# One phase for the message stage and the dense product of layer 0, and unrolled projections, in a four-layer GNN kernel

### Which function is being tuned?

```
messages = x[src] @ W.T + b                      # one row per edge
out      = segment_sum(messages * agg_weight, dst)
x        = layernorm(x + out)
```

### What was edited?

1. `zeros` shrinks from 128 x 6400 to 128 x 1280 values. One DMA still zeroes a whole window, but its source is the small tile read five times, so its contiguous pieces are 2,560 bytes instead of 12,800.
2. ACT issues the first 8 windows of zeroing at the start of setup, ahead of its loads of `tile_src`; the other 49 it issues in the blocks phase, ahead of the loads of blocks. The 57 at the end of setup are gone, so setup no longer waits for them.
3. The phases p0 and split are gone. Their work stands in the blocks phase: PE transposes and projects the windows of x ahead of everything else; DVE copies the transposes out of PSUM and makes the messages behind its computation of places and ahead of the 104 batches, split five windows at a time; SP stores the messages in ten DMAs ahead of its loads of keys; POOL gathers the carried ones between its ramps and the scatters. ACT has no part in it. The pieces of the carried windows are made behind the 104 batches.
4. In p1, p2 and p3 the loops are written out with constant addresses: PE transposes straight from the sources, the staging copies of POOL and DVE are gone, and the semaphores of the staging with them.

`ZERO_BLOCKS` is 10, `ZEROED_EARLY` 8 and `PART` 5; the split of five windows works on 128 x 640 values.

```diff
@@ setup
-    zeros = ...sbuf_tensor("zeros", [P, WINDOWS * P], BF16)
+    mem.zeros = zeros = ...sbuf_tensor("zeros", [P, ZERO_BLOCKS, P], BF16)
             def _(act):
+                act.wait_ge(zeros_made, 1)
+                for w in range(ZEROED_EARLY):
+                    zero_window(act, mem, w).then_inc(mem.zeroed, 16)
                 whole = PAIR_TILES // P
...
-                act.wait_ge(zeros_made, 1)
-                for w in range(ALL_WINDOWS):
-                    act.dma_start(block_window(mem, w), zeros[:].rearrange("p (k r) -> p k r", r=P)
-                                  ).then_inc(mem.zeroed, 16)
+def zero_window(eng, mem, w):
+    shape = [P, WINDOWS // ZERO_BLOCKS, ZERO_BLOCKS, P]
+    return eng.dma_start(block_window(mem, w).rearrange("p (a k) r -> p a k r", k=ZERO_BLOCKS),
+                         mem.zeros[:].unsqueeze(1).broadcast_to(shape))
@@ phase_project (p1, p2, p3)
+                def turn(w):
+                    if w >= 2:
+                        pe.wait_ge(copied, before + w - 1)
+                    for j, source in enumerate(sources):
+                        last = nc.tensor.transpose(turned[w % 2][:, j, :], source[:, w, :], mem.ident[:])
+                    last.then_inc(transposed, 1)
...
+                turn(0)
+                for w in range(1, WINDOWS):
+                    turn(w)
+                    multiply(w - 1)
+                multiply(WINDOWS - 1)
@@ phase_blocks, SP (ahead of the loads of keys)
+                for n in range(WINDOWS // PART):
+                    sp.wait_ge(message_made, PART * (n + 1))
+                    sp.dma_start(by_window(mem.message_rows[...]), message[:, n % 2]).then_inc(stored[n % 2], 16)
@@ phase_blocks, DVE (behind the places, ahead of the batches)
+                copy_turned(0)
+                for n in range(WINDOWS // PART):
+                    if n >= 2:
+                        dve.wait_ge(stored[n % 2], 16 * (n // 2))
+                    for i in range(PART):
+                        w = n * PART + i
+                        if w + 1 < WINDOWS:
+                            copy_turned(w + 1)
+                        dve.wait_ge(message_summed, w + 1)
+                        nc.vector.scalar_tensor_tensor(message[:, n % 2, i, :], message_ps[w % 2], mem.agg[:], mem.b0[:],
+                                                       ALU.mult, ALU.add).then_inc(message_made, 1)
+                    dve.wait_ge(message_made, PART * (n + 1))
+                    done = split_pieces(...)
@@ phase_blocks, POOL
+                for n in range(2):
+                    pool.wait_ge(stored[n], 16 * ((WINDOWS // PART + 1 - n) // 2))
+                for c in range(CARRY):
+                    pool.indirect_dma_start(carried[:, c, :], None, mem.message_rows, ...)
                 pool.wait_ge(mem.zeroed, 16 * ALL_WINDOWS)
@@ phase_blocks, ACT
+                for w in range(ZEROED_EARLY, ALL_WINDOWS):
+                    zero_window(act, mem, w).then_inc(mem.zeroed, 16)
@@ phase_blocks, PE
+                turn_x(0)
+                for w in range(1, WINDOWS):
+                    turn_x(w)
+                    project(w - 1)
+                project(WINDOWS - 1)
                 pe.wait_ge(made, 1)
```

More of the change, by code:

```diff
@@ L402, in phase_project @@
         with nc.Block() as block:
[L403 to L412, removed]
@@ L424, in turn, with multiply @@
                     last.then_inc(transposed, 1)
-                def multiply(w, s):
+                def multiply(w):
                     pe.wait_ge(copied, before + w + 1)
-                    pe.wait_ge(sums_free, before + w + 1)
+                    if w >= 2:
+                        pe.wait_ge(sums_free, before + w - 1)
                     for k, (j, weight) in enumerate(products):
-                        last = nc.tensor.matmul(sums[s][:], mem.xt[:, s, j, :], weight,
+                        last = nc.tensor.matmul(sums[w % 2][:], mem.xt[:, w % 2, j, :], weight,
@@ L431, in multiply @@
                                                 start=(k == 0), stop=(k == len(products) - 1))
                     last.then_inc(summed, 1)
[L435 to L442, removed]
+                pe.wait_ge(prepared, call)
@@ L444, in _ @@
+                turn(0)
[3 more added lines that the diff above has]
+                multiply(WINDOWS - 1)
             @block.scalar
             def _(act):
[L446 to L452, removed]
+                for w in range(WINDOWS):
+                    act.wait_ge(transposed, before + w + 1)
+                    if w >= 2:
+                        act.wait_ge(summed, before + w - 1)
+                    nc.scalar.activation(mem.xt[:, w % 2, 0:len(sources), :], turned[w % 2][:],
+                                         ACT.Copy).then_inc(copied, 1)
@@ L454, in _ @@
             @block.vector
             def _(dve):
[L456 to L469, removed]
                 if prepare:
@@ L473, in _ @@
                 dve.sem_inc(prepared, 1)
[L474 to L480, removed]
-                    finish_pass(i)
-                finish_pass(passes - 1)
+                for w in range(WINDOWS):
+                    dve.wait_ge(summed, before + w + 1)
+                    finish(dve, w, sums[w % 2]).then_inc(sums_free, 1)
 CHUNK = 10
@@ L639, in phase_blocks @@
         before = sb("before", [P, PAIR_TILES], I32)
[L640 removed]
+        row_f = count
         part_f = sb("part_f", [P, PAIR_TILES])
@@ L720, in _ @@
                                             ALU.bitwise_xor).then_inc(counted, 1)
+                dve.wait_ge(carried_in, 16 * CARRY)
+                done = split_pieces(nc, dve, [pieces[:, WINDOWS:ALL_WINDOWS, k, :] for k in range(PIECES)],
+                                    carried[:], rest[:, 0:CARRY, :], link, done)
+                dve.sem_inc(message_made, 1)
                 for j, w in enumerate(order):
```

90 lines of the change are left out of this document (40 added, 50 removed).

### Where does the old version spend its time?

The page is one execution under the profiler, slowest core; times in us unless marked ns, Lnnn a source line. Parts: engine busy times, 40 slices in busy tenths (PEclk is TensorE's granted clock), DMA queues, the critical chain, the costliest instruction groups (busy, mean ns, idle before and its releaser), DMA issues. The chain is left out here.

```text
span 4867.7 us, 91404 instructions
## 1 busy us (share of the span) xinstructions
PE 3424.7 (70%) x30194; PEld 2902.9 (60%) x30195; DVE 2602.4 (53%) x5663; ACT 1662.6 (34%) x3760; POOL 1865.1 (38%) x1956
## 2 busy tenths in 40 slices
PE   0021002888887359999999647984599999999995
PEld 0021001887777338888888536873277777777774
DVE  3058998665555670000000161106588888888888
ACT  0021000444433145000000020003188888888885
POOL 1027777777770000000000000001276666666663
PEclk9998556999999779999999878997799999999998
DMA  9935333333333223333333226980344444444444
GB/s 348 430 118 165 122 121 102 122 124 119 115 110 109 54 89 114 130 111 113 123 111 111 94 68 213 317 284 2 99 136 135 135 133 135 135 133 135 133 136 100
DMA packets 342863, 679.40 MB, mean 140 GB/s; under 512 B 67077, under 2 KB 269103, under 8 KB 313311
## 3 DMA queue, kind: packets, MB, share of 16 engines
q1 hardware_dynamic: 251982, 369.70, 23.9%
q10 hardware_dynamic: 19186, 187.67, 10.0%
q0 software_dynamic: 71456, 118.57, 9.3%
HBM read 536.86 MB, written 138.88 MB: 139 GB/s over the span
## 5 line engine op out<-in xcount | busy, mean ns | idle before, releaser
L937 PE MATMUL s1n_sums_ps<-weigh_pieces,s1n_blocks 128*128 128x258 bf16 x8550 | 972.8, 276 | 139.0 <-DVEq L1523 129.8
L1311 POOL DMA_INDIRECT s_rows<-b_rows,step_src x888 | 904.8, 1019 | 398.3 <-issue 237.3
L937 PEld LDWEIGHTS s1n_sums_ps<-weigh_pieces,s1n_blocks 128*128 128x128 bf16 x8550 | 839.6, 98 | 272.0 <-DVEq L1523 132.2
L740 POOL DMA_INDIRECT blocks<-b_value,b_place x831 | 848.3, 1021 | 271.2 <-issue 251.8
L800 PE MATMUL b_sums_ps<-m_pieces,b_turned 128*128 128x128 bf16 x8550 | 488.8, 220 | 363.7 <-DVE x_one L729 363.7
L800 PEld LDWEIGHTS b_sums_ps<-m_pieces,b_turned 128*128 128x128 bf16 x8550 | 481.8, 98 | 363.8 <-issue 363.8
L773 ACT ACTIVATE b_turned<-b_turned_ps 128x1024 bf16<-128x1024 bf16 x399 | 336.3, 954 | 977.0 <-PE b_turned_ps L787 787.6
L729 DVE TENSOR_TENSOR x_one<-x_one,b_sums_ps 128x512 f32<-128x512 f32 (+1 forms) x741 | 478.0, 668 | 330.7 <-PE b_sums_ps L800 330.7
L451 ACT ACTIVATE xt<-p_turned 128x128 f32<-128x128 f32 (+2 forms) x200 | 68.7, 356 | 1401.1 <-PE p_turned L423 1400.7
L1426 PE MATMUL s_z_ps<-l_nodes,l_acc 128*128 x1776 | 500.8, 405 | 44.3
L1411 PE MATMUL s_z_ps<-w,s_edge 128*128 128x256 f32 x1776 | 468.4, 386 | 74.3 <-issue 42.0
(11 more groups left out here) (219 smaller groups left out, 4405.3 us busy)
## 6 DMA issues: line engine op xcount, KB each, us to landing
blocks<-zeros ACTq DMA_DIRECT2D x57, 1600.0 KB, 38.5
b_blocks<-blocks ACTq DMA_DIRECT2D x57, 1600.0 KB
s1n_blocks<-blocks SPq DMA_DIRECT2D x57, 1600.0 KB, 6.8
s_blocks<-blocks SPq DMA_DIRECT2D x57, 1600.0 KB, 8.2
s_edge<-edge_attr SPq DMA_DIRECT2D x888, 64.0 KB, 2.0
b_keys<-key_rows SPq DMA_DIRECT2D x104, 512.0 KB, 3.8
s_rows<-b_rows,step_src POOLq DMA_INDIRECT x888, 2.8
blocks<-b_value,b_place POOLq DMA_INDIRECT x831
```

Of the source, the lines that this page charges most:

```text
L740: pool.indirect_dma_start(flat, bass.IndirectOffsetOnAxis(ap=place[:, t:t + 1], axis=0), value[:, t:t + 1], None).then_inc(placed[b % 4], 16)
L937: last = nc.tensor.matmul(sums_ps[j % SUM_SLOTS][:], blocks[:, j % BLOCK_SLOTS, k, :], pieces[:, k, e, :], start=(k == 0 and e == 0), stop ...
L1311: pool.indirect_dma_start(rows[:, u, :], None, mem.b_rows, bass.IndirectOffsetOnAxis(ap=mem.step_src[:, STEPS * g + u:STEPS * g + u + 1], ...
```

### How long did it take before?

| | |
|---|---|
| time, median of 3 | 4871.45 us |
| profiled execution: its time / its span | 4869.53 / 4867.7 us |
| busy: PE / DVE / POOL / ACT | 70% / 53% / 38% / 34% of the span |
| mean DMA rate | 140 GB/s |
| setup | 0 to 231 us |
| projection p0 | 231 to 302 us |
| split of the messages | 302 to 336 us |
| blocks and dense product of layer 0 | 336 to 1631 us |
| layers 1 to 3 | 1631 us to the end |

### What was expected?

Layer 0 was bounded by DMA zeroing, then POOL's scatters, then a 165 us tail; p1 to p3 were serial stages. Layer 0's -17 and the projections' -12 gave -29, so 4842 us, range 4808 to 4870.

### Faster or slower?

The edit saved 0.87% of the run time.

The changed kernel takes 4828.9 us, median of 4 runs (4828.0 to 4831.6), beside 4872.4 for the kernel before in the same sitting (4868.1 to 4873.7): a ratio of 0.9913, 95% interval 0.9896 to 0.993. That is 43.5 us less by the medians, with an interval of 34 to 51; the forecast was 29 less. The two profiled executions differ by 37.9 us (spans 4867.7 and 4829.8), and it is these that are taken apart here.

The account below looks back on a forecast made before the run.

Parts of the forecast that it names:

- The main claim on layer 0: Layer 0: the 127 us setup gives back are spent before the first scatter, at 364 instead of 366; in all -17.
- the size of the projections: p1 to p3: written out without staging and loop ends, they gain 12 us, bounds 3 and 15.
- That caps the gain: p1 to p3: PE's idle time of 7, 4.9 and 2.9 us limits the gain to 14.8 us.
- The pace of counting: Blocks phase: while zeroing runs, each batch waits for its load of keys, 5.1 us; 29 batches counted by its end.
- The line through two packet sizes: Zeroing: 9.5 ns fixed and 0.0364 ns a byte, so 103 ns for 2,560 bytes and 4.11 us a window.
- that rival: Zeroing: DRAM reads or writes capped near 358 GB/s, 4.58 us a window, 4870 us, no change; chance 0.03.
- The scatter stage: Layer 0, POOL's 831 scatters: 1086 us long, with some 29 batches counted ahead.
- Starving messages: Blocks phase: message stores take turns with 476 ns packets, 20 us each; nothing counted ahead, 4834 us; chance 0.11.
- The slow zeroing: Blocks phase: small pieces make windows dearer, over 0.2% slower from 4.76 us a window, 4933 at the high end; chance 0.07.
- Setup held to 130: Setup ends at 130 us, scatter starts at 390, 4868 us, no change; chance 0.12.
- whole rows would be faster: Zeroing keeps 12,800-byte packets: setup ends at 90, a window costs 3.81 us, total 4811 us; chance 0.15.
- counting ahead: Layer 0's scatters: 28 batches counted before the first scatter save 0.51 us each, -14.5 us of POOL.

Follow-up runs that it names:

- whole rows alone: The changed kernel with ZERO_BLOCKS 50, so zeroing pieces of 12,800 bytes, and three scratch tiles sharing the keys' space: 4805.9 us, ratio 0.9849.

### Why was the prediction right, and where it was not?

**Right.** The direction, the range (4808 to 4870), and the shape: zeros ready at 7.6 (7.5); DMA idle from 62 to 104 (61 to 104); the place chain at 117.4 (116); splits of messages done at 210.7 (209); first scatter at 357.1 (364); the tail from last scatter to the end of layer 0's products 165.0, unchanged, as expected. The main claim on layer 0 held: what setup gives back (123 us, 127 in the forecast) is spent before the first scatter, which moves 9. That the scatter lands within 7 us of the forecast is in part luck: setup and the keys were off in opposite directions, as told below. Layer 0 was forecast at 17, and the run with the old projections measures 18, though the profiled executions show 11.

**Wrong: the size of the projections,** -12 with a cap of 14.8 against 23.7 in the trace and 24 to 29 in two runs. The step that failed is "That caps the gain": I took PE's busy record for its work. In the steady part of p1, PE is recorded busy for 1.09 us a window (34.97 for 32) where the changed kernel needs 1.00 in all. The better bound comes from repeating rows: the period of two windows, 2.48 us, against twice the shorter gap, 2.00. That gives up to 12 us for p1, and 11.4 were measured. This term was 11.7 short; layer 0 gave 6 less than forecast in the trace, and 3.2 lie in stages between: together the 8.9 from -29 to -37.9. The two terms missed in opposite directions, so the sum is nearer than its parts.

**Wrong inside layer 0, with errors that met.** The wait for `tile_src` brought the key step to 68.9, 31.6 us later, not 26.6; setup ended at 107.6, not 104. The pace of counting was 5.8 us, not 5.1, and 22 batches were ahead, not 28; with them went only 25 loads at 1.14 us, 28 us of transfers for the forecast's 39, which brought the first scatter forward. And a window cost less than the 4.11 us I took: with zeroes alone 407 GB/s, and 1,600 KB are 1.638 MB, so 4.03 us:

```profile
DMA packets 2927, 7.33 MB, mean 407 GB/s; under 512 B 64, under 2 KB 64, under 8 KB 2927
```

The line through two packet sizes was 2% high. The Trainium skill (DMA: Bandwidth & Descriptors, Why small descriptors are slow) led to an estimate of 3.93, 2.5% low. The Trainium skill's limit of about 358 GB/s for a core (DMA: Bandwidth & Descriptors, Specifications) does not show with this one core at work: this row and the 431 GB/s of whole rows lie above it, and that rival is refuted. The scatter stage was forecast at 1086 and took 1097.9: nine of the twelve are the 11 ns for each scatter, which no row of before could tell, and the other three the six batches that were not ahead.

**The rivals.** Starving messages came true with whole rows alone, where they cost some 14 us and held back keys that would have cost more. The slow zeroing, which decided from 4.60 us, did not happen. Setup held to 130 did not happen, but its argument did: what stands behind the zeroes, `carry_rows` or `key_rows`, is what the run with `tile_src` ahead then waited for. That whole rows would be faster was a rival at 4811, and it was true of another kernel: built, it gives a ratio of 0.9849, which is 4799 beside the 4872 of the kernel before above.

**What I did not ask.** The working had both numbers, -14.5 for counting ahead and 1.27 for each of its loads, 31 loads: 39 us of transfers for 14.5 of POOL. I put them in one formula and did not set them side by side. Measured, it is 28 for 11. Holding the keys back would have been the better kernel, by 8 us at the last scatter and 11 by the ratios, which is at the edge of what can be told.

### What carries over to other kernels?

Where every DMA engine is full until a certain point, order what stands in front of it by what the path needs, not by what is ready: here keys fetched early held the first scatter by 19 us to give 11, and messages that starved cost some 14 us while the first scatter still gained 42. A load that some engine needs goes ahead of bulk zeroes in its queue (this order gave 25 us), and bulk transfers keep their large pieces (0.2 us on each of 49 windows here). For a chain of PE, ACT and PE with a loop around it, read the bound from the period between like rows, since the busy share hides a part of what is to be gained: the forecast's cap of 14.8 us stood where 23.7 were.

### What did the runs show of the hardware that I had not expected?

- How long a small store takes beside a bulk one goes with the packets of the bulk: 320 KB of messages in 512-byte pieces landed in 10.2 us beside 2,560-byte packets, 17.7 beside 6,400 and 33.8 beside 12,800.
- Alone, those three packet sizes ran at 407, 426 and 431 GB/s.
- With some 740 more packets below 512 bytes, among an equal number of packets, a 26 us stretch moved 119 GB/s instead of 400, at a busy share of about 1 in both.
- POOL's indirect DMAs have fine levels: 954, 965 or 968 ns at the least in layer 0's scatters (medians 4 ns above), 942 or 945 in the loads of the edges phase. One added ramp moved both phases by 3 ns, three added waits none.
- 22 batches of DVE's counting beside the scatters, or ahead of them, are 11.2 us of POOL, 0.51 each.
- In p1, PE's record was 34.97 us for 32 windows behind staged copies and 31.92 for the same matmuls without them.
